# A third place for the masks of own blocks, and a tail whose combinations two engines share

## What was changed

The masks of chunks from THIRD = 76 on rotate over three places; the third lies in 32 tiles of `h_own` that nothing reads once the features of the other half are done. VectorE then waits for the chunk three before instead of two before. In the tail, unpacking goes by batch (one or two steps in one instruction set) instead of by step, over four places (`um` and the bytes of `m1`, `m2` and `cmp`) instead of two. Combination 7 (the last of part 0) and the finals 2 to 7 go from GpSimd to VectorE, placed between its unpackings; before, VectorE did final 7 alone. GpSimd keeps the combinations 0 to 6 and the finals 0 and 1. Output rows have a place for each final.

```diff
@@ -57,6 +57,9 @@
 JUNK_SLOTS = 8
 W = FO + 2
 PK_SLOTS = 4
+UM_SLOTS = 4
+THIRD = NCH2 + CPB_B + 4
+POOL_FINALS = 2
...
@@ -186,6 +189,14 @@
 def act_compares(c):
 
     return ACT_K * min(c, NCH2) + ACT_K_B * max(c - NCH2, 0)
+
+
+def mask_slot(c):
+
+
+
+
+    return c % 2 if c < THIRD else (c - THIRD + 2) % 3
 
 
 def act_share(c):
...
+        third = h_own[:, 0:T // 2, :].rearrange("p t f -> p (t f)").bitcast(U8)
+        masks1 = [m1[:, 0, :], m1[:, 1, :], third[:, 0:CH]]
+        masks2 = [m2[:, 0, :], m2[:, 1, :], third[:, CH:2 * CH]]
+        unpacked = [um[:, :, :, :].rearrange("p s m x -> p (s m x)").rearrange("p (m x) -> p m x", m=4)]
+        unpacked += [v[:, :, :].rearrange("p s c -> p (s c)").rearrange("p (m x) -> p m x", m=4) for v in (m1, m2, cmp)]
 
...
@@ -328,7 +343,18 @@
 
             return sums[:, n % 2, IT_B:IT, :, 0:FO], low[:, IT_B:IT, :, 0:FO]
 
-        def combine(eng, n):
+        def combined(n):
+
+            if n < GROUPS - 1:
+                return S["comb_done"], n + 1
+            if n == GROUPS - 1:
+                return S["v_comb_done"], 1
+            r = n - GROUPS
+            return (S["final_done"], r + 1) if r < POOL_FINALS else (S["v_final_done"], r - POOL_FINALS + 1)
+
+        steps_of = {"comb_chain": 0, "v_comb_chain": 0}
+
+        def combine(eng, n, chain):
 
 
 
@@ -336,24 +362,17 @@
             part, r = divmod(n, GROUPS)
             sl = slice(OT + r * UT, OT + (r + 1) * UT)
             so, lo = unit_sums(n)
-            at_end = n == UNITS - 1
-            ts = slice(UT, 2 * UT) if at_end else slice(0, UT)
-            chain = S["end_chain"] if at_end else S["comb_chain"]
-            before = 0 if at_end else min(n, GROUPS) * COMB_OPS + max(n - GROUPS, 0) * FINAL_OPS
-            ta, tb, cu, row = t1[:, ts, :], t2[:, ts, :], d1[:, 0:UT], feat_own[:, r * UT:(r + 1) * UT, :]
-            done = [0]
+            ts = slice(0, UT) if chain == "comb_chain" else slice(UT, 2 * UT)
+            ta, tb, cu, row = t1[:, ts, :], t2[:, ts, :], d1[:, ts], feat_own[:, r * UT:(r + 1) * UT, :]
 
             def then(op):
-                done[0] += 1
-                op.then_inc(chain, 1)
-                eng.wait_ge(chain, before + done[0])
-
-            if at_end:
-                eng.wait_ge(S["comb_done"], GROUPS)
-            elif n >= 1:
-                eng.wait_ge(S["comb_done"], n)
+                steps_of[chain] += 1
+                op.then_inc(S[chain], 1)
+                eng.wait_ge(S[chain], steps_of[chain])
+
             if part == 0:
 
+                eng.wait_ge(S["post_done"], OB + r + 1)
                 then(eng.tensor_scalar(cu, ki[:, sl], nc3, c1, ALU.mult, ALU.add))
                 for factor in (pr, ppr, empty):
                     then(eng.tensor_tensor(factor[:, sl], factor[:, sl], cu, ALU.mult))
@@ -364,6 +383,7 @@
                 then(eng.tensor_tensor(row, row, xh[:, r % 2, 0, :, :], ALU.add))
             else:
 
+                eng.wait_ge(*combined(r))
                 eng.wait_ge(S["f_mean_done"], 2)
                 then(eng.tensor_tensor(tb, f_mean[:, :].unsqueeze(1).broadcast_to([P, UT, FO]), spread(empty[:, sl], UT),
                                        ALU.mult))
...
@@ -433,7 +445,7 @@
...
-                    sp.wait_ge(S["unpack_done"], 4 * steps_to(k - LOAD_SLOTS))
+                    sp.wait_ge(S["unpack_done"], 4 * (k - LOAD_SLOTS + 1))
                 sp.dma_start(pk[:, slot, :, :].rearrange("p b x -> p (b x)"), pk_dram[r, g]).then_inc(pk_in[slot], 16)
 
             def load_xh(r):
@@ -443,11 +455,8 @@
                     sp.dma_start(xh[:, r % 2, i, :, :], rows[:, r * UT:(r + 1) * UT, :]).then_inc(xh_in[r % 2], 16)
 
             def store_out(r):
-                if r < GROUPS - 1:
-                    sp.wait_ge(S["comb_done"], GROUPS + r + 1)
-                else:
-                    sp.wait_ge(S["end_done"], 1)
-                sp.dma_start(out[:, r * UT:(r + 1) * UT, :], o_sb[:, r % 2, :, :]).then_inc(o_out[r % 2], 16)
+                sp.wait_ge(*combined(GROUPS + r))
+                sp.dma_start(out[:, r * UT:(r + 1) * UT, :], o_sb[:, r, :, :]).then_inc(o_out[r % 2], 16)
...
@@ -617,7 +626,7 @@
                 if n >= 1:
                     act.wait_ge(S["added_done"], n)
                 if n >= 2:
-                    act.wait_ge(S["comb_done"], n - 1)
+                    act.wait_ge(*combined(n - 2))
                 for to, part, scale in zip(unit_sums(n), hop2_parts(n), (2.0, 2.0 / LO)):
                     act.activation(to, part, ACT.Copy, scale=scale).then_inc(S["taken_done"], 1)
 
@@ -777,16 +786,20 @@
                 dve.wait_ge(S["cmp_done"], compares(c + 1))
                 dve.wait_ge(S["act_cmp_done"], act_compares(c + 1))
                 dve.wait_ge(S["edge_done"], 2 * (c + 1))
-                if c >= 2:
+                if c > THIRD:
+                    dve.wait_ge(S["mm_done"], c - 2)
+                elif c == THIRD:
+                    dve.wait_ge(S["post_done"], OB)
+                elif c >= 2:
                     dve.wait_ge(S["mm_done"], c - 1)
-                dve.scalar_tensor_tensor(m1[:, c % 2, :].bitcast(U32), cmp[:, c % 2, :].bitcast(U32), MASK_BITS,
+                dve.scalar_tensor_tensor(masks1[mask_slot(c)].bitcast(U32), cmp[:, c % 2, :].bitcast(U32), MASK_BITS,
                                          edge[:, c % 2, :].bitcast(U32), ALU.bitwise_and, ALU.bitwise_and)\
                     .then_inc(S["mask_done"], 1)
 
             def mask2(c):
                 dve.wait_ge(S["mask_done"], 2 * c + 1)
-                dve.scalar_tensor_tensor(m2[:, c % 2, :].bitcast(U32), edge[:, c % 2, :].bitcast(U32), MASK_BITS,
-                                         m1[:, c % 2, :].bitcast(U32), ALU.bitwise_and, ALU.bitwise_xor)\
+                dve.scalar_tensor_tensor(masks2[mask_slot(c)].bitcast(U32), edge[:, c % 2, :].bitcast(U32), MASK_BITS,
+                                         masks1[mask_slot(c)].bitcast(U32), ALU.bitwise_and, ALU.bitwise_xor)\
                     .then_inc(S["mask_done"], 1)
 
             chain = S["gm_chain"]
...
@@ -852,20 +865,24 @@
                 dve.scalar_tensor_tensor(to, m2b, 3, to, ALU.logical_shift_left, ALU.bitwise_or)\
                     .then_inc(S["pack_done"], 1)
 
-            def unpack(d):
-                k, r, rj = STEPS[d]
+            def unpack(k):
+                r, g = BATCHES[k]
                 if k < len(BATCHES) - 1:
                     dve.wait_ge(pk_in[batch_slot(k)], 16 * (k // LOAD_SLOTS + 1))
                 else:
                     dve.wait_ge(S["pack_done"], len(PACKS))
-                if d >= 2:
-                    dve.wait_ge(S["step_done"], d - 1)
-                src = pk[:, batch_slot(k), rj % 2, :]
-                dve.tensor_scalar(um[:, d % 2, 0, :].bitcast(U32), src, MASK_BITS, None, ALU.bitwise_and)\
-                    .then_inc(S["unpack_done"], 1)
+                if k >= UM_SLOTS:
+                    dve.wait_ge(S["step_done"], steps_to(k - UM_SLOTS))
+                elif k > 0:
+                    dve.wait_ge(S["mm_done"], NCH1)
+                    dve.wait_ge(S["pack_done"], len(PACKS))
+                first = 1 if known(r, 2 * g) else 0
+                src = pk[:, batch_slot(k), first:, :].rearrange("p b x -> p (b x)")
+                to = unpacked[k % UM_SLOTS][:, :, first * 2 * UR:].bitcast(U32)
+                dve.tensor_scalar(to[:, 0, :], src, MASK_BITS, None, ALU.bitwise_and).then_inc(S["unpack_done"], 1)
                 for i in range(1, 4):
-                    dve.tensor_scalar(um[:, d % 2, i, :].bitcast(U32), src, i, MASK_BITS, ALU.logical_shift_right,
-                                      ALU.bitwise_and).then_inc(S["unpack_done"], 1)
+                    dve.tensor_scalar(to[:, i, :], src, i, MASK_BITS, ALU.logical_shift_right, ALU.bitwise_and)\
+                        .then_inc(S["unpack_done"], 1)
 
             value(0)
             mask2(0)
@@ -905,15 +922,22 @@
                 if own_pair(c) in PACKS:
                     pack(c, PACKS.index(own_pair(c)))
 
-            for d in range(len(STEPS)):
-                unpack(d)
-                if d == F_STEP + 2:
+            closes = [BATCHES.index((r, CPO - 1)) for r in range(GROUPS)]
+            for k in range(len(BATCHES)):
+                unpack(k)
+                if k == closes[0] + 2:
                     dve.wait_ge(S["f_sum"], 1)
                     dve.reduce_sum(f_mean[:, :], acc[:, 0, :].rearrange("p (t f) -> p f t", f=FO), AX.X)\
                         .then_inc(S["f_sum"], 1)
                     dve.wait_ge(S["f_sum"], 2)
                     dve.tensor_scalar(f_mean[:, :], f_mean[:, :], 1.0 / N, None, ALU.mult).then_inc(S["f_mean_done"], 1)
-            combine(dve, UNITS - 1)
+                    combine(dve, GROUPS - 1, "v_comb_chain")
+                for r in range(POOL_FINALS, GROUPS):
+                    if k == closes[r] + UM_SLOTS:
```

(51 more changed lines are left out.)

## The program it belongs to

```
h = relu(layernorm(x))
e = leaky_relu(h @ a1 + (h @ a2).T, 0.2)
U = softmax(where(adj > 0, e, -9e15), axis=1)        # 8192 x 8192
prop_u = U @ h                                        # first hop
rowsum = sum(U * 0.5 * U, axis=1)
feat = coe2 * (prop_u - h*rowsum) + (1 - coe2) * (h + prop_u - h*rowsum)
feat = soft_threshold(feat, 1e-6)
pu = U @ feat                                         # second hop
odd = coe0 * (feat - coe3 * pu) + (1 - coe0) * h0
out = x + coe1 * (pu + (feat - coe3 * pu) * rowsum) + (1 - coe1) * odd
```

## Where the time went without the edit

| what | value |
|---|---|
| time, median of 3 runs | 1056.14 us (1055.61 to 1057.69) |
| the profiled execution's time | 1056.37 us |
| its span, slowest core | 1054.8 us (all cores: 1042.8 to 1054.8) |
| busy share of the span | PE 78%, VectorE 81%, ScalarE 72%, GpSimd 51% |
| 300 to 400 us, blocks of the other half | PE busy 72.21 of 100, DMA share 1.00, 336 GB/s |
| 800 to 900 us, own blocks | PE busy 92.39 of 100, DMA share 0.95, 313 GB/s |
| 900 to 960 us | PE busy 60.00 of 60 |
| 980 to 1020 us, tail | PE busy 27.65 of 40, GpSimd 30.02 of 40 |
| 1020 to 1055 us, tail | PE busy 21.38 of 35, VectorE 19.97, GpSimd 20.49 |

### One profiled run, no edit

How to read it: one execution, slowest core, us unless ns; L and a number is a source line. 1 busy time by engine, 2 the same in 40 slices (tenths; PEclk the granted TensorE clock), 3 DMA queues, 4 the chain that set the end, 5 groups by cost and what they waited for, 6 DMA issues and landing times.

```text
span 1054.8 us, 31410 instructions; the slowest of 8 cores (1042.8 to 1054.8 us)
## 1 busy us (share of the span) xinstructions
PE 827.0 (78%) x12525; PEld 809.1 (77%) x12525; DVE 854.2 (81%) x1365; ACT 757.5 (72%) x719; POOL 533.3 (51%) x667
## 2 busy tenths in 40 slices
PE   3965677767767676767699889969889989999775
PEld 2865667667767666767699779969899989999764
DVE  6998999798689678978998999787978868684755
ACT  4877899867867786779687888868877777850001
POOL 2440000880285038403858686764848483664856
PEclk9999899989888987998999998989999999999998
DMA  9997299999999999999999999999999899921121
GB/s 269 318 338 240 77 319 343 323 325 342 344 325 327 341 346 313 345 327 341 293 331 319 323 324 329 302 325 306 339 307 302 311 294 316 304 105 46 38 86 37
DMA packets 49480, 296.45 MB, mean 281 GB/s; under 512 B 5750, under 2 KB 8886, under 8 KB 15670
## 3 DMA queue, kind: packets, MB, share of 16 engines
q1 hardware_dynamic: 49334, 294.45, 84.8%
HBM read 288.36 MB, written 6.06 MB: 279 GB/s over the span
## 4 chain that ended last, share of the span: by engine, by line
DMA 39%; PE 21%; DVE 13%; ACT 11%; issue 9%; POOL 6%; DVEq 0%; ACTq 0%; POOLq 0%; SPq 0%
DMA adjb<-adj 38%; ACT edge L539 8%; PE acc L997 5%; PE acc L995 5%; PE acc L971 5%; PE acc L973 5%; DVE m L788 3%; DVE m L782 3%; DVE cmp L773 2%; ACT cmp L531 1%; PE acc L944 1%; POOL sums L372 1%; DVE um L709 1%; POOL nodes L1066 1%; ACT w L582 1%
## 5 line engine op out<-in xcount | busy, mean ns | idle before, releaser
L995 PE MATMUL acc<-w,m 128*128 128x132 f16 x4096 | 542.7, 230 | 169.6 <-DVE m L788 159.5
L995 PEld LDWEIGHTS acc<-w,m 128*128 128x128 fp8e4 x4096 | 426.7, 104 | 182.2 <-issue 182.2
L997 PE MATMUL acc<-w,m 128*128 128x132 f16 x4096 | 543.0, 233 | 3.2 <-issue 3.2
L539 ACT ACTIVATE edge<-adjb 128x2048 uint8<-128x2048 f32 x248 | 468.7, 1908 | 105.4 <-DMA adjb<-adj 104.1
L997 PEld LDWEIGHTS acc<-w,m 128*128 128x128 fp8e4 x4096 | 417.3, 102 | 3.4 <-issue 3.4
L773 DVE TENSOR_SCALAR cmp<-f1row,nodes 128x512 uint8<-128x512 f32 (+1 forms) x512 | 347.2, 719 | 0.3 <-DVE small L801 0.2
L782 DVE SCALAR_TENSOR_TENSOR m<-cmp,edge 128x1024 uint32<-128x1024 uint32 x128 | 168.2, 1314 | 132.8 <-ACT edge L539 78.4
L531 ACT ACTIVATE cmp<-f1row,nodes 128x512 uint8<-128x512 f32 (+1 forms) x256 | 197.1, 821 | 45.3 <-DVE m L788 45.3
L1100 POOL TENSOR_TENSOR sums<-sums,low 128x528 f32<-128x528 f32 (+1 forms) x12 | 20.7, 1722 | 368.3 <-ACT low L607 368.3
L788 DVE SCALAR_TENSOR_TENSOR m<-edge,m 128x1024 uint32<-128x1024 uint32 x128 | 173.3, 1354 | 0.2
L973 PE MATMUL acc<-w,m 128*128 128x128 f16 x1472 | 169.5, 219 | 0.0
(11 more groups left out here) (156 smaller groups left out, 866.4 us busy)
## 6 DMA issues: line engine op xcount, KB each, us to landing
adjb<-adj SPq DMA_DIRECT2D x248, 1024.0 KB, 16.6
w<-x SPq DMA_DIRECT2D x7, 1024.0 KB, 18.0
mask_scratch<-pk SPq DMA_DIRECT2D x19, 256.0 KB, 18.6
pk<-mask_scratch SPq DMA_DIRECT2D x19, 256.0 KB, 2.7
w<-adj SPq DMA_DIRECT2D x4, 1024.0 KB, 20.1
feat_own<-adj SPq DMA_DIRECT2D x2, 1024.0 KB, 27.3
pk<-adj SPq DMA_DIRECT2D x2, 1024.0 KB, 27.5
f1row<-f_scratch SPq DMA_DIRECT2D x4, 512.0 KB, 11.3
```

The lines of the kernel that those rows point to most:

```text
L539: act.activation(edge[:, c % 2, i % 2 * (CH // 2):(i % 2 + 1) * (CH // 2)], half_of(i), ACT.Relu, scale=CLASS_SCALE).then_inc(S["edge_done ...
L995: pe.matmul(acc[:, i, 0:2 * W], m1[:, c % 2, cs].bitcast(F8), w1[:, j, 0, :], start=first, stop=False, skip_group_check=True)
L997: last = pe.matmul(acc[:, i, 2 * W:4 * W], m2[:, c % 2, cs].bitcast(F8), w1[:, j, 1, :], start=False, stop=final, skip_group_check=True)
```

## A guess before measuring

Nothing alone bounds the main loop: PE and VectorE wait for each other by turns, lacking a buffer; in the tail POOL (GpSimd) sets the pace. 1056 - 7 (third place) - 2 (tail) = 1047 us, range 1037 to 1056.

## Timing with the edit

Change in run time: -0.57%.

The changed kernel takes 1051.27 us (median of 4 runs, 1048.89 to 1051.95) against 1056.28 us before on the same chip (4 runs). The ratio is 0.9943 with a 95% interval of 0.9917 to 0.9969, so 6.0 us faster by the ratio (3.3 to 8.8) and 5.0 us by the medians. The profiled execution took 1051.48 us, its slowest core spans 1049.9 us.

A forecast was written before the change was run, and what follows sets the result against it.

The forecast's parts named there:

- The step on the third place: Main loop from chunk 76 on: a third mask place lets VectorE run one chunk further ahead, returning 7 us.
- At 336 GB/s the loads fill the time: Main loop: the third place returns at most about the DMA engines' idle part, 3 to 5% of 350 us, 10 to 16 us.
- The step on the tail: Tail: finals moved to VectorE, last unpacking near 1034 instead of 1040, four finals of 4.2 us behind it; 2 us gained.
- The strongest way to the other side: VectorE becomes the tail's bottleneck, late loads cost 8 us, third place returns only 4; time 1060 us; slower 0.10.
- 1 us a step alone and nearly 2 beside POOL: Tail: cost of VectorE's unpacking per step, 1 us alone and nearly 2 us while GpSimd works beside it.

## Afterwards

### Why the prediction was right, and which term was mis-sized

The time was forecast 9 us lower, at 1047 us; it fell by 5.0 us, to 1051.27. Direction and range held, the size was nearly twice what came.

**The main cause.** The gain comes from the third place for the masks, which lets VectorE make the masks of a chunk while TensorE still uses those of two others. The third place alone, with the old tail, made the kernel 4.2 us faster (ratio 0.9961, 0.9943 to 0.9979); the new tail alone 0.9 us (ratio 0.9992, 0.9974 to 1.0010, not told from nothing). Together they account for the measured 5.0 us (6.0 by the ratio, 3.3 to 8.8). About half of the 4.2 us came on every core (the mean span fell by 2.3 us), the rest is that the latest core, which sets the time, fell back less far behind the mean of the eight (4.6 us instead of 6.9).

**The step on the third place: 7 us forecast, 4.2 us measured.** The mechanism was as described. VectorE and TensorE waited for each other by turns, 32.8 us for masks to be freed and 34.2 us for masks to be made; with three places the first wait vanished and the second fell to 24.5 us. What the forecast sized too generously is the room that the loads leave. It took 3 to 5% of 350 us as idle, 10 to 16 us, from two stretches of the slowest core with DMA shares of 0.97 and 0.95. Over the longer stretch that core had 0.97:

```profile
600.00:880.00 280.00, 251.32 (x4207) 249.65 (x4205) 228.05 (x297) 222.25 (x222) 182.11 (x261) 0.96 0.97 316
```

The mean over the eight cores was 0.98, and the third place is first written at 574 us in the changed kernel, which leaves some 310 us until TensorE is full. By these figures 6 to 9 us were idle, as an estimate. The kernel after has a DMA share of 0.98 to 1.00 from 600 to 900 us at 313 to 328 GB/s, and ScalarE's wait for adjacency rose from 39.4 to 53.8 us: a part of what VectorE no longer waits for, it waits for further up. That the loads cap the gain was shown by letting them bring only half their bytes from chunk 76 on: then three places are 12.3 us faster than two (1036.21 against 1048.54 us), where with full loads they are 4 to 5 us faster. "At 336 GB/s the loads fill the time" was the right kind of bound; the 7 us were a guess below a bound that itself was drawn too wide.

On the rate, the Trainium skill (HBM Reference, Specifications (TRN2)) says that two cores share a memory domain and that each gets about 358 GB/s when both stream. The trace has 336 GB/s at a DMA share of 1.00 in the blocks of the other half with all eight cores at work, 6% under that figure, which agrees in kind; no run here had a core stream alone.

**The step on the tail: 2 us forecast, about nothing measured.** The tail is the stretch from ScalarE's last taking of first-hop sums to the end of the last final; a final is the combination that makes output rows of a unit. Averaged over the cores the tail was 94.6 us before and 94.5 after, in one execution each. The new tail alone moved the time by 0.9 us with an interval across zero; the times by themselves would allow the 2 us, the tails show nothing of them (on another chip, too, it was 95.1 us with the old tail and 95.1 with the new one). The forecast was a small difference of two large terms: the last unpacking 6 us earlier, and four finals of 4.2 us in a row behind it, 17 us in all. The first term held, the last unpacking ended 5.9 us earlier in the mean over the cores (77.1 us after the last taking instead of 83.0; 78.1 instead of 82.7 on the slowest cores). The second is the one that was mis-sized, by little on each side: the four finals took 17.4 us, and what had stood behind the last unpacking before was 11.6 us, where the forecast's own figures (1040 to 1052.45) made it 12.4. So 5.9 us were won and 5.8 lost, where the forecast had 6 and 4.6 and counted 2.

**What held the new tail back was the loads.** The forecast named the loads of packs that wait behind stores of finals, but it had only one such load in its rows, of 2.7 us. In the kernel after the three on the chain took 4.6, 5.1 and 2.6 us from their own issue; the first two are the second and the third load of a burst that SyncE issues as soon as the store is out. VectorE stood idle for 15.9 us of the tail waiting for packs (7.4 us before). With the stores issued after all loads, and nothing else changed, the last unpacking ended 12.2 us earlier still (64.9 us after the last taking), the tail shrank from 94.5 to 82.7 us and the kernel to a ratio of 0.9850 (0.9822 to 0.9877), 9.9 us beyond the change itself. With two more finals (2 and 3 of 0 to 7) given back to GpSimd, the ratio stayed at 0.9940 (0.9920 to 0.9961): they are not among the four that come last, of which no run gave any to GpSimd, and final 3 waits for masks that are loaded behind an earlier store.

**The strongest way to the other side** was that VectorE becomes the tail's bottleneck, its finals are slowed and the loads behind them come late, which costs 8 us, with only 4 us back from the third place. The 4 us came true, the 8 us didn't. The loads did come late, but the finals ran at about the speed assumed (4.4 us each), as GpSimd had nothing left to do beside them.

How much GpSimd's work slows VectorE can be read in the unpackings of the changed kernel. VectorE's rows in order of time:

```profile
961.38 1.09 DVE L884 TENSOR_SCALAR m<-pk 128x512 uint32<-128x512 uint32 x3
...
964.96 2.46 DVE L884 TENSOR_SCALAR m<-pk 128x512 uint32<-128x512 uint32 x3
...
968.21 2.26 DVE L884 TENSOR_SCALAR cmp<-pk 128x512 uint32<-128x512 uint32 x3
...
1005.97 1.09 DVE L884 TENSOR_SCALAR m<-pk 128x512 uint32<-128x512 uint32 x3
```

The same three instructions take 1.09 us while GpSimd works on 4 numbers a partition (961 us) or not at all (1006 us), and 2.2 to 2.5 us while it works on 256 elements a partition (964 to 974 us). The Trainium skill (SBUF — State Buffer, SBUF: two separate sides) says that VectorE, in a two-port mode or with two inputs from SBUF, and GpSimd share a pair of ports as an exclusive lock, and that the loser waits for the other's whole instruction. The trace agrees in that VectorE is slowed only while GpSimd moves much data; which mode VectorE was in no run here shows. This cost was in the forecast ("1 us a step alone and nearly 2 beside POOL"); unpacked by batches of two steps it came to less, 0.7 us a step alone (961.04 to 962.47 for a batch) and 1.6 beside GpSimd (967.34 to 970.47).

### What to carry to other kernels

When two engines wait for each other by turns, another buffer removes that wait, but what it returns is bounded by the next supplier. Read how much of its time that one is idle, over the whole stretch and on all cores, and count on part of this only: 4.2 us came where two stretches of one core made 10 to 16 us seem idle and the whole stretch 6 to 9.

A term that is the difference of two larger ones is no more certain than they are: here 5.9 us won and 5.8 us lost made nothing of a forecast of 2.

In this tail the work that was moved off GpSimd brought nothing as long as the loads waited in SyncE's order behind stores of finals. Look on the chain for a transfer that is issued right after an unrelated store; here moving the four stores that stood between loads behind them all was worth 9.9 us, more than the whole change, and giving each final a place of its own in the output buffer, as the change does, is what makes that order possible.

### What was unexpected of the hardware

A wait of PE in the tail costs more than its length, since the granted clock is lower for some microseconds after it. Busy time by stage of the changed kernel, around the load behind the store of final 1 and then around the one behind the store of final 3:

```profile
998.00:1000.00 2.00, 2.00 (x39) 2.00 (x37) 0.23 (x1) 0.00 (x0) 1.52 (x3) 1.00 0.00 0
...
1002.00:1005.00 3.00, 0.24 (x5) 0.06 (x2) 1.09 (x4) 0.00 (x0) 0.00 (x0) 1.00 0.86 234
1005.00:1007.00 2.00, 1.50 (x17) 1.54 (x18) 1.72 (x7) 0.00 (x0) 0.00 (x0) 0.70 0.10 34
1007.00:1009.00 2.00, 2.00 (x21) 2.00 (x20) 1.90 (x7) 0.00 (x0) 0.00 (x0) 0.50 0.00 0
1009.00:1011.00 2.00, 2.00 (x37) 2.00 (x35) 1.53 (x4) 0.00 (x0) 0.00 (x0) 0.94 0.00 0
...
1028.00:1030.00 2.00, 0.49 (x7) 0.52 (x8) 2.00 (x8) 0.00 (x0) 0.00 (x0) 0.93 0.00 0
1030.00:1032.00 2.00, 2.00 (x22) 2.00 (x20) 1.63 (x4) 0.00 (x0) 0.00 (x0) 0.50 0.03 8
1032.00:1034.00 2.00, 2.00 (x29) 2.00 (x28) 1.59 (x4) 1.09 (x2) 0.00 (x0) 0.72 0.00 0
```

PE did 39 matrix multiplications in 2 us before it ran dry near 1002 us, and 21 in the 2 us from 1007 at a granted clock of 0.50, the lower of its two levels (1.2 GHz of 2.4), until it was back at full speed near 1009. In such a stretch half of PE's pace is lost. By the counts of these rows, against some 20 multiplications a microsecond at full clock, that is 1.6 to 1.8 us for each of the two places, as an estimate. With no load behind a final the clock stands at 1.00 in every stretch from 1000 to 1044 us (only an earlier wait of PE, before 995 us, is followed by a low clock there, 0.66 from 995 to 1000, and the changed kernel has that one too, 0.81 from 976 to 985). This is a part of the 11.8 us which that order saved; how large a part was not measured by itself.

The cores of one execution end far apart: in the profiled execution of the changed kernel the spans go from 1038.9 to 1049.9 us, at granted clocks that don't rank them (0.928 to 0.947, the slowest core at 0.937). With light loads and three places they lie between 1028.6 and 1032.9 us, with light loads and two places between 1036.1 and 1047.1. All executions say the same: from the first core to the last it is 6.1 us on average with light loads and three places, 10.1 with light loads and two, 11.8 for the kernel before on that chip. So the light loads alone brought the cores little closer; light loads and a third place did. That each core then runs at the pace of its own engines is my reading and was not tested by itself.
